# The delta loop's logistic gates: one operation of ScalarE in place of a Tanh and a product of VectorE

## The chip, the cores and the metric

One core of a Trainium2 chip runs the whole program: TensorE (matrix products into eight banks of PSUM), VectorE, ScalarE and GpSimd for everything elementwise, SyncE for DMAs. Each engine works through its own list in order and meets the others by semaphores. The metric is the time of one execution in device microseconds; the runs shown are executions of the same program on the same data.

## The reference, cut to what matters

Two layers of attention and experts on x of 32 x 256 x 128. Only the first one's attention (the "delta loop") is touched:

```
qkvz = x @ W_in;  q, k, v, z = split(qkvz)
qkv  = silu(causal_conv4(concat(q, k, v)))       # 16 heads of 64, silu(u) = u * logistic(u)
q = l2norm(q) * 64**-0.5;  k = l2norm(k)         # eps 1e-6 inside the root
# per token:  S *= exp(g);  S += k (v - k S) * beta;  o = q S
y = norm_w * o * rsqrt(mean(o*o) + 1e-6) * silu(z)
x = x + y @ W_o
```

## The kernel before

The loop handles 64 steps, each of 64 tokens of two sequences side by side (128 rows). Four steps make a pair of sequences; the first of the four has no state to carry in, the other 48 steps have. `U` = 8 steps are written out in the loop's body, which runs eight times. Within a step the triangular system of 64 tokens is solved by doubling: levels `l` = 1 to 5, each in two halves `G` of eight heads. Of each half TensorE makes `a` (VectorE masks it into `yb`), `t` (ScalarE copies it to `T`) and `tt` (ScalarE copies it to `TT`). Between them stand the corrections r1 to r4 and o, whose banks VectorE empties into `rb`, `X` and `o`, and, wherever TensorE would wait, pieces of the next projections: four taps each of `k0 k1 v0 v1` (the convolution folded into the weights) and one each of the gates `z0 z1`.

The order on each engine is written by hand, one function per engine. Banks go round in named rings. `proj` has two banks, so in its order `v1 z0 z1 k0 k1 v0` each name needs the bank of the one two before: z0 that of v0, z1 that of v1. `fill` on TensorE waits until that one is done.

Before the change every projection goes through two engines. ScalarE's `tanh_of` (L1248) writes tanh of half the value to `th`, and VectorE's `silu` (L1521) computes (th + 1) x value from the bank into `k2`, `v2` or `z2` and frees the bank. That is twice the silu of the value or of half of it; the weights of v are halved ahead, so that v comes out right, and the doubled k, q and z are made good by 4e-6 in the norms and by 0.5 in the output weights. The queries go the same way: GpSimd's convolution (L1414, L1419) fills `qa`, ScalarE writes `qt`, VectorE's `silu_q` (L1532) multiplies. After the loop's last step `U` only the tail of solving and output is run.

At the end of a step (`decayed`): ScalarE takes the exponential of the decay (`ex`, L1290), copies the turned keys (`kqT`, L1225) and the queries (L1306, L1307), TensorE makes the key products (L1010), turns the scaled z (L979) and projects it out (L991). GpSimd multiplies z by o (L1441), k by the decay (L1475), and makes the root for the scale of z.

Of the kernel before, what the change touches and what calls it, by code (L numbers as in the profile page):

```python
# [20 lines left out]
P = 128  # L21
TPB = 2
# [239 lines left out]
def delta_weights(ctx, nc, W_in, conv_w, wc):  # L262


    parts = 4
    n = 2 * KV // parts
    win = ctx.enter_context(nc.sbuf_tensor("win_stage", [P, 2, n], F32))
    cw = ctx.enter_context(nc.sbuf_tensor("cw_stage", [P, 2, n, TAPS], F32))
    loaded = [ctx.enter_context(nc.semaphore(f"cw_loaded{i}")) for i in range(2)]
    used = ctx.enter_context(nc.semaphore("cw_used"))  # L270
    halved = ctx.enter_context(nc.semaphore("win_halved"))
# [12 lines left out]
    def sync(sp):  # L284
        for k in range(2, parts):
            sp.wait_ge(used, TAPS * (k - 1))
            load(sp, k)

    def gpsimd(pool):
        half = 0  # L290
        for k in range(parts):
            pool.wait_ge(loaded[k % 2], 32 * (k // 2 + 1))
            if k * n >= KV:
                pool.tensor_scalar(win[:, k % 2, :], win[:, k % 2, :], 0.5, None, ALU.mult).then_inc(halved, 1)
                half += 1
                pool.wait_ge(halved, half)
# [429 lines left out]
def delta_attention(nc, c, w, x_all, mr, gates, decay_rows, turns, sendings):  # L726
# [43 lines left out]
    with ExitStack() as ctx:  # L770
        def sb(name, shape, dt=F32):
            return ctx.enter_context(nc.sbuf_tensor(name, shape, dt))
# [10 lines left out]
        th = sb("th", [P, 2, 512])  # L783
# [44 lines left out]
        th_ready = signal("th_ready", proj.uses.per)  # L828
# [4 lines left out]
        qt_ready = signal("qt_ready", 2 * U)  # L833
# [385 lines left out]
        def _(act):  # L1219
            start_signals(act, actb.done, hT_ready, th_ready, sq_k, sq_q, qt_ready, q_ready, sq_o, mb_ready, rhsb_ready)  # L1220
# [19 lines left out]
            th_seen = [0]  # L1240

            def tanh_of(b, ch):
                n = th_seen[0]
                th_seen[0] += 1
                assert proj.uses.all[n] == ch
                act.wait_ge(proj.full.sem, proj.full.at(b, n + 1))
                act.wait_ge(proj.done.sem, proj.done.at(b, n + 1 - 2))
                nc.scalar.activation(th[:, n % 2, :], proj.banks[n % 2][:, :], ACT.Tanh,  # L1248
                                     scale=1.0 if ch[0] == "v" else 0.5).then_inc(th_ready.sem, 1)
# [7 lines left out]
            def tanh_q(b, f):  # L1257
                for half in range(2):
                    act.wait_ge(qa_ready.sem, qa_ready.at(b, 2 * f + half + 1))
                    act.wait_ge(qs_ready.sem, qs_ready.at(b, 2 * f))  # L1260
                    nc.scalar.activation(qt[:, 4 * half:4 * half + 4, :], qa[:, 4 * half:4 * half + 4, :], ACT.Tanh,
                                         scale=0.5).then_inc(qt_ready.sem, 1)
# [21 lines left out]
            def decayed(b, t):  # L1284
# [15 lines left out]
                tanh_of(b, "k0")  # L1300
# [7 lines left out]
                tanh_of(b, "k1")  # L1308
# [29 lines left out]
            for ch in KK:  # L1338
                tanh_of(0, ch)
            squares_k(0, -1)  # L1340
            h_to_sbuf(0, 1, "h1", kept=False)
            tanh_q(0, 0)
# [5 lines left out]
            with act.Fori(0, turns) as b:  # L1348
                for t in range(U):
                    right_side(b, t)  # L1350
                    squares_k(b, t)
                    tanh_of(b, "v0")
                    for l in range(1, LEVELS):
                        if l < LEVELS - 1:
                            for G in range(2):
                                columns(b, f"t.{l}.{G}", group(T, G), l, left)
                        if l == 4:
                            tanh_of(b, "z0")
                            h_to_sbuf(b, t + 2, "h")
# [12 lines left out]
            b, t = turns - 1, U  # L1372
            right_side(b, t)
            tanh_of(b, "v0")
            tanh_of(b, "z0")
            tanh_of(b, "z1")
# [5 lines left out]
        def _(pool):  # L1382
# [42 lines left out]
            def rsqrt_k(b, f):  # L1425
                lone_wait(pool, ss_k.sem, ss_k.at(b, f + 1), pool_passed)
                chain(b, pool.tensor_scalar(rs[:, f % TPB, 1, :], ss[:, 1, :], 4e-6, None, ALU.add))
                pool.tensor_tensor(rs[:, f % TPB, 1, :], rs[:, f % TPB, 1, :], c["halves"][:, 0:H0], ALU.pow
                                   ).then_inc(rs_ready.sem, 1)

            def keep_q(b, t):

                lone_wait(pool, dveb.done.sem, dveb.done.at(b, dveb.uses.at(t, "sq") if t >= 0 else 1), pool_passed)
                pool.tensor_scalar(rs[:, (t + 1) % TPB, 0, :], ss[:, 0, :], 1e-6 * D0, 1e-6 * D0 * 4e-6, ALU.mult, ALU.add
                                   ).then_inc(q_kept.sem, 1)
# [65 lines left out]
        def _(dve):  # L1501
            start_signals(dve, proj.done, dveb.done, h_ready, ss_k, ss_o, k_ready, rhs_ready, ks_ready, yo_ready, qs_ready,
                          tt_ready)
# [11 lines left out]
            def silu(b, ch, dst):  # L1515
                n = proj.emptied
                proj.emptied += 1
                assert proj.uses.all[n] == ch
                dst = dst[:, int(ch[1]) * 8:int(ch[1]) * 8 + 8, :].rearrange("p h d -> p (h d)")
                dve.wait_ge(th_ready.sem, th_ready.at(b, n + 1))  # L1520
# [6 lines left out]

            def silu_q(b, f):
                for half in range(2):
                    v = qa[:, 4 * half:4 * half + 4, :]  # L1530
                    dve.wait_ge(qt_ready.sem, qt_ready.at(b, 2 * f + half + 1))
                    dve.scalar_tensor_tensor(v, qt[:, 4 * half:4 * half + 4, :], 1.0, v, ALU.add, ALU.mult  # L1532
                                             ).then_inc(qs_ready.sem, 1)
# [29 lines left out]
            def decayed(b, t):  # L1563
                actb.was_done(dve, b, t, "k.1")
                if t % STEPS != STEPS - 2:
                    dve.wait_ge(*kd_of(b, t + 1))
                silu(b, "k0", k2)
# [14 lines left out]
                silu(b, "k1", k2)  # L1582
# [45 lines left out]
            for ch in KK:  # L1628
                silu(0, ch, k2)
            sum_squares_k(0, 0)  # L1630
            silu_q(0, 0)
# [5 lines left out]
            with dve.Fori(0, turns) as b:  # L1637
                for t in range(U):
# [6 lines left out]
                    for l in range(1, LEVELS):  # L1645
                        step = f"r{l}" if l < 5 else "o"
                        for G in range(2):
# [14 lines left out]
                            if (l, G) == (LEVELS - 1, 0):  # L1662
                                silu(b, "z0", z2)
                            if (l, G) == (LEVELS - 1, 1):
                                silu_q(b, t + 1)
# [3 lines left out]
                                silu(b, "z1", z2)  # L1669
# [14 lines left out]
                    if goes_on(t):  # L1684
# [6 lines left out]
                        dveb.was_done(dve, b, t, "ks.1")  # L1691
                        dve.tensor_tensor(v2[:, :, :], v2[:, :, :], X[:, :, :], ALU.subtract
# [13 lines left out]
            silu(b, "v0", v2)  # L1706
            silu(b, "z0", z2)
            silu(b, "z1", z2)
# [1736 lines left out]
def delta_stage(nc, c, x_all, a, tiles, sendings):  # L3445
    with ExitStack() as ctx:
# [19 lines left out]
        with ExitStack() as early:  # L3466
# [8 lines left out]
            with ExitStack() as s:  # L3475
# [16 lines left out]
                def vector(dve):  # L3492
                    dve.wait_ge(rest, 16 * len(pairs))
                    dve.tensor_scalar(wo[:, :, :], wo[:, :, :], nw[:, :], 0.5, ALU.mult, ALU.mult).then_inc(scaled, 1)
# [83 lines left out]
```

## Time and profile before

| what | value |
|---|---|
| median of three runs | 5913.27 us (5898.34, 5913.27, 5915.76) |
| profiled execution, first to last instruction | 5889.4 us |
| its own time | not shown beside the span; the three runs lie 8.9, 23.9 and 26.4 us above the span |
| busy over the span | TensorE 5116.8 us (87%), VectorE 3572.9 (61%), ScalarE 2858.6 (49%), GpSimd 2687.1 (46%) |
| granted TensorE clock, mean | 0.935 |
| ScalarE's Tanh of projections (L1248) | 391 times, mean 595 ns |
| ScalarE's Tanh of queries (L1261) | 130 times, mean 622 ns |
| table loads in the whole program | 3 of 1283 ns |

The page cuts the span in 40 slices. In slices 2 to 23 TensorE is busy in nine tenths or more: that is the delta loop. Behind it the experts and the second layer show less even shares. Times in the rows below are microseconds from the span's start. A row in brackets tells how long the engine was idle before it and who released it.

### The profile page before, as it was taken

What the parts mean: (1) busy time and instruction counts of PE and PEld (TensorE: products, weight loads), DVE (VectorE), ACT (ScalarE), POOL (GpSimd) and SP (SyncE); (2) the same over time, 40 slices, a digit from 0 to 9 for tenths busy, and PEclk for the clock granted to TensorE, in tenths of its full rate; (3) what the DMA queues carried; (4) which work ended last, traced back from release to release, by engine and by line L of the source; (5) the groups of instructions that cost most, each with busy time, mean ns of one, the idle gap of its engine ahead of it and who ended that gap; (6) DMA issues with size and microseconds to landing.
All of it is one profiled execution on the core that took longest, in us unless ns stands there. A gap on an engine that the chain in (4) does not pass through costs nothing. (4 is left out here: it accounts for less than half of the span.)

```text
span 5889.4 us, 206293 instructions
## 1 busy us (share of the span) xinstructions
PE 5116.8 (87%) x78381; PEld 3850.7 (65%) x78382; DVE 3572.9 (61%) x6984; ACT 2858.6 (49%) x5746; POOL 2687.1 (46%) x3045
## 2 busy tenths in 40 slices
PE   4899999999999999999999876689997999995596
PEld 3666666666676666666666644556665666664596
DVE  6666666666666666666666655544445666664444
ACT  1555555555555555555555412433332545551275
POOL 5766666666666666666666533410002000005553
PEclk9999999999999999999999978899998999995598
DMA  4000000000000000000000012200000000001124
GB/s 114 21 25 26 25 25 24 23 25 26 25 25 25 25 26 25 25 26 25 25 26 25 18 40 55 84 1 0 0 0 3 1 0 0 0 0 55 42 70 131
DMA packets 126316, 167.38 MB, mean 28 GB/s; under 512 B 33016, under 2 KB 110880, under 8 KB 123052
## 3 DMA queue, kind: packets, MB, share of 16 engines
q1 hardware_dynamic: 94924, 123.07, 6.9%
q0 software_dynamic: 14080, 26.64, 1.3%
q10 hardware_dynamic: 16640, 8.39, 0.7%
q8 instruction: 460, 7.54, 0.5%
q14 instruction: 212, 1.74, 0.1%
HBM read 118.84 MB, written 105.69 MB: 38 GB/s over the span
## 5 line engine op out<-in xcount | busy, mean ns | idle before, releaser
L942 PE MATMUL bank<-wc,shifted 128*128 128x512 f32 (+1 forms) x2344 | 1070.5, 577 | 11.4 <-issue 8.1
L942 PEld LDWEIGHTS bank<-wc,shifted 128*128 128x128 f32 x2344 | 409.8, 197 | 297.7 <-issue 284.9
L1332 ACT ACTIVATE TT<-bank 128x512 bf16<-128x512 f32 x640 | 367.6, 594 | 361.3 <-PE bank L1068 248.0
L1419 POOL TENSOR_TENSOR qa<-qa,qt 128x512 f32<-128x512 f32 x390 | 487.6, 1272 | 34.8 <-POOL qt L1414 34.8
L1097 PE MATMUL bank<-X,kqe 64*64 64x64 f32 x12480 | 447.3, 221 | 41.6 <-DVE rb L1604 19.5
L1414 POOL TENSOR_TENSOR qt<-qp,cq 128x256 f32<-128x256 f32 x780 | 459.2, 620 | 23.2 <-POOL qa L1419 23.2
L1097 PEld LDWEIGHTS bank<-X,kqe 64*64 64x64 f32 x12480 | 399.6, 135 | 88.0 <-issue 78.2
L1650 DVE TENSOR_TENSOR yb<-bank,masks 128x512 bf16<-128x512 f32 x512 | 351.9, 687 | 162.8 <-PE bank L1049 162.8
L1332 ACT ACTIVATE T<-bank 128x512 bf16<-128x512 f32 x512 | 287.1, 595 | 252.3 <-PE bank L1061 250.3
L3295 DVE TENSOR_REDUCE mxp_full<-bank_full 128x2 f32<-128x512 f32 x524 | 325.6, 685 | 111.4 <-PE bank_full L3044 111.4
L1806 POOL IOTA ids_l1m<- 128x128 int32 x1 | 0.2, 245 | 761.5 <-ACTq L146 761.5
L1049 PEld LDWEIGHTS bank<-T,mTb 128*128 128x128 bf16 x5120 | 202.6, 97 | 211.6 <-ACT T L1332 81.1
L1441 POOL TENSOR_TENSOR z<-z,o_rows 128x1024 f32<-128x1024 f32 x66 | 155.9, 2362 | 390.8 <-DVE z L1521 390.8
L1455 POOL TENSOR_SCALAR_AFFINE_SELECT kqe<-kqe 128x512 f32<-128x512 f32 x260 | 171.5, 660 | 325.1 <-DVE kqe L1577 295.8
L3213 ACT ACTIVATE pr_full<-bank_full 128x512 f32<-128x512 f32 x516 | 266.4, 603 | 97.6 <-PE bank_full L3073 97.6
L1049 PE MATMUL bank<-T,mTb 128*128 128x64 bf16 x5120 | 259.0, 194 | 48.0 <-ACT T L1332 48.0
L2806 POOL MEMSET ob<- 128x128 f32 x1 | 0.2, 204 | 655.8 <-POOLq L2919 655.8
L1604 DVE TENSOR_TENSOR rb<-v,bank 128x512 bf16<-128x512 f32 x260 | 178.2, 685 | 116.7 <-PE bank L1097 116.7
L1248 ACT ACTIVATE th<-bank 128x512 f32<-128x512 f32 x391 | 232.6, 595 | 25.8 <-PE bank L942 13.3
L3292 DVE TENSOR_REDUCE mxp_win<-bank_win 128x4 f32<-128x508 f32 x264 | 163.0, 681 | 110.2 <-PE bank_win L3035 110.2
L1414 POOL TENSOR_TENSOR qa<-qp,cq 128x256 f32<-128x256 f32 x260 | 153.5, 621 | 162.4 <-DVE TT L1592 158.7
L1592 DVE TENSOR_TENSOR TT<-mTb,mask 64x1024 bf16<-64x1024 bf16 x130 | 101.4, 780 | 204.3 <-ACT mTb L1297 202.2
(547 smaller groups left out, 12800.1 us busy)
## 6 DMA issues: line engine op xcount, KB each, us to landing
sent_l0f<-blank_l0f SPq DMA_DIRECT2D x64, 528.0 KB
sent_l1m<-blank_l1m SPq DMA_DIRECT2D x64, 528.0 KB
xin<-sent_l1m SPq DMA_DIRECT2D x139, 66.0 KB
taken_l1m<-back_l1m SPq DMA_DIRECT2D x16, 512.0 KB, 8.6
xin<-sent_l0f SPq DMA_DIRECT2D x75, 66.0 KB, 1.8
x_sb<-in_L_attn_x_dram SPq DMA_DIRECT2D x32, 128.0 KB, 2.8
cw_stage<-in_L_attn_conv_w_dram SPq DMA_DIRECT2D x4, 1024.0 KB, 6.3
x_rows<-x_sb ACTq DMA_DIRECT2D x8, 512.0 KB, 11.6
```

What stands on the lines that cost most here:

```text
L942: mm = pe.matmul(bk[:, cols], src[:, j, :], w["wc"][:, j, at * 512 + cols.start:at * 512 + cols.stop], start=(j == 0), stop=(j == TAPS - 1 ...
L1049: mm = pe.matmul(bk[:, i * HALF:(i + 1) * HALF], mTb[:, hh, :], left(T[:, hh, :], l), start=True, stop=True)
L1097: mm = pe.matmul(bk[of(s), i * D0:(i + 1) * D0], a[of(s), hh, :], X[of(s), hh, :], start=True, stop=True)
L1248: nc.scalar.activation(th[:, n % 2, :], proj.banks[n % 2][:, :], ACT.Tanh, scale=1.0 if ch[0] == "v" else 0.5).then_inc(th_ready.sem, 1)
L1332: nc.scalar.activation(dst, bk[:, :].rearrange("p (h a u) -> p h a u", h=8, u=1 << l), ACT.Copy).then_inc(actb.done.sem, 1)
L1414: ins = pool.tensor_tensor((qt if n else qa)[:, H, of(s)], qp[:, H, at:at + BS], tap, ALU.mult)
L1419: ins = pool.tensor_tensor(qa[:, H, :], qa[:, H, :], qt[:, H, :], ALU.add)
L1455: pool.affine_select(out=v, in_=v, compare_op=ALU.not_equal, fill=1.0, base=-s * BS, pattern=[[0, HALF_H], [-1, BS]], channel_multiplier=1 ...
L1604: ins = dve.tensor_tensor(rb[:, hs, :], v2[:, hs, :], bk, ALU.subtract)
L1650: dve.tensor_tensor(group(yb, G), bk[:, :].rearrange("p (a n) -> p a n", n=HALF), c["masks"][:, l, :].unsqueeze(1).to_broadcast([P, 8, HAL ...
L3213: nc.scalar.activation(pr[0:KEYS, u % 2, i, :], bk[0:KEYS, :], ACT.Exp, scale=SCALE).then_inc(st.done.sem, 1)
L3295: dve.tensor_reduce(mxp[:, 2 * first:2 * first + 2, at], bk[:, :].rearrange("p (s k) -> p s k", s=2), AX, ALU.max).then_inc(sc.done.sem, 1)
```

## The change

Tanh and product become one `ACT.Silu` on ScalarE, straight from the bank into `k2`, `v2`, `z2`, and in place on `qa` for the queries. ScalarE now frees the banks of `proj` and signals `qs_ready`. `th`, `qt`'s use for it, the halvings and the factor 4 of the norms go. Some of the operations stand elsewhere: v0 behind a wait for r3.1 (whose reading of the old v must be over) and between `T` and `TT` of level three, v1 behind `TT` of level three, k0 and k1 together behind the queries' copies.

```diff
-            def tanh_of(b, ch):
-                n = th_seen[0]
...
-                nc.scalar.activation(th[:, n % 2, :], proj.banks[n % 2][:, :], ACT.Tanh,
-                                     scale=1.0 if ch[0] == "v" else 0.5).then_inc(th_ready.sem, 1)
+            def silu(b, ch, dst):
+                bk = proj.empty(act, b, ch)
+                half = int(ch[1]) * 8
+                nc.scalar.activation(dst[:, half:half + 8, :].rearrange("p h d -> p (h d)"), bk[:, :], ACT.Silu
+                                     ).then_inc(proj.done.sem, 1)
...
-            def tanh_q(b, f):
+            def silu_q(b, f):
                 for half in range(2):
+                    v = qa[:, 4 * half:4 * half + 4, :]
                     act.wait_ge(qa_ready.sem, qa_ready.at(b, 2 * f + half + 1))
-                    act.wait_ge(qs_ready.sem, qs_ready.at(b, 2 * f))
...
+                    nc.scalar.activation(v, v, ACT.Silu).then_inc(qs_ready.sem, 1)
...
-                tanh_of(b, "k0")
                 decay(0)
                 decay(1)
...
-                tanh_of(b, "k1")
+                if t % STEPS != STEPS - 2:
+                    act.wait_ge(*kd_of(b, t + 1))
+                silu(b, "k0", k2)
+                silu(b, "k1", k2)
                 query_rows(b, 0)
...
-                    tanh_of(b, "v0")
                     for l in range(1, LEVELS):
...
                         if l == 4:
-                            tanh_of(b, "z0")
+                            silu(b, "z0", z2)
                             h_to_sbuf(b, t + 2, "h")
+                        if l == 3:
+                            dveb.was_done(act, b, t, "r3.1")
+                            silu(b, "v0", v2)
                         for G in range(2):
                             columns(b, f"tt.{l}.{G}", group(TT[t % 2], G), l, right)
-                        if l == 2:
-                            tanh_of(b, "v1")
+                        if l == 3:
+                            silu(b, "v1", v2)
+                            silu_q(b, t + 1)
                         if l == 4:
-                            tanh_of(b, "z1")
+                            silu(b, "z1", z2)
                             squares_q(b, t + 1)
-                        if l == 3:
-                            tanh_q(b, t + 1)
...
-            def silu(b, ch, dst):
...
-                dve.scalar_tensor_tensor(dst, th[:, n % 2, :], 1.0, proj.banks[n % 2][:, :], ALU.add, ALU.mult
-                                         ).then_inc(proj.done.sem, 1)
...
-                    dve.scalar_tensor_tensor(v, qt[:, 4 * half:4 * half + 4, :], 1.0, v, ALU.add, ALU.mult
-                                             ).then_inc(qs_ready.sem, 1)
...
                             if (l, G) == (LEVELS - 1, 1):
-                                silu_q(b, t + 1)
                                 odd_columns()
...
-                        if l == 3:
-                            dveb.was_done(dve, b, t, "r3.1")
-                            silu(b, "v0", v2)
-                            silu(b, "v1", v2)
```

ScalarE's list in levels three and four of a step, before (`bank` 0 and 1 are those of the projections; `T` and `TT` rows of 64x8 are level three, of 32x16 level four):

```order
L1332 ACTIVATE T<-bank4 128x64x8 [waits to_act_full]
L1332 ACTIVATE T<-bank5 128x64x8 [waits to_act_full]
L1332 ACTIVATE TT0<-bank2 128x64x8 [waits to_act_full]
L1332 ACTIVATE TT0<-bank3 128x64x8 [waits to_act_full]
L1261 ACTIVATE qt<-qa 128x512 [waits qs_ready]
L1261 ACTIVATE qt<-qa 128x512 [waits qs_ready,qa_ready]
L1332 ACTIVATE T<-bank4 128x32x16 [waits to_act_full]
L1332 ACTIVATE T<-bank5 128x32x16 [waits to_act_full]
L1248 ACTIVATE th<-bank0 128x512 [waits proj_done,proj_full]
```

And the same stretch of ScalarE's list now:

```order
L1319 ACTIVATE T<-bank4 128x64x8 [waits to_act_full]
L1319 ACTIVATE T<-bank5 128x64x8 [waits to_act_full]
L1234 ACTIVATE v2<-bank0 128x512 [waits proj_full]
L1319 ACTIVATE TT0<-bank2 128x64x8 [waits to_act_full]
L1319 ACTIVATE TT0<-bank3 128x64x8 [waits to_act_full]
L1234 ACTIVATE v2<-bank1 128x512 [waits proj_full]
L1247 ACTIVATE qa<-qa 128x512 [waits qa_ready]
L1319 ACTIVATE T<-bank4 128x32x16 [waits to_act_full]
L1319 ACTIVATE T<-bank5 128x32x16 [waits to_act_full]
L1234 ACTIVATE z2<-bank0 128x512 [waits proj_full]
```

v0 and v1 now stand among the copies that TensorE reads next, v1 behind the second `TT` copy; their Tanhs stood earlier, at the start of the step and behind level two.

ScalarE's list at the end of a step, from the squares of o to the keys of the step after next, now (before, no table load stood here, and the Tanhs of k0 and k1 stood ahead of `ex` and behind the queries' copies):

```order
L1267 ACTIVATE sqT<-o_rows 128x1024 [waits to_dve_full]
L1275 ACT_TABLE_LOAD
L1275 ACTIVATE ex<-bank3 128x512 [waits to_dve_done]
...
L1216 ACTIVATE kqT<-bank5 128x4x128 [waits to_act_full]
...
L1290 ACTIVATE kqT<-qa 128x4x128 [waits qs_ready]
L1291 ACTIVATE kqT<-qa 128x4x128
L1234 ACT_TABLE_LOAD
L1234 ACTIVATE k2<-bank0 128x512 [waits proj_full]
L1234 ACTIVATE k2<-bank1 128x512 [waits proj_full]
```

Two loads of ScalarE's function table stand in every step that had none: one ahead of `ex`, one ahead of k0.

## Rows read from the trace of the kernel before

**Rows 1.** Busy time by engine over the loop, with its columns.
```profile
core 0: us, PE busy (x) PEld busy (x) DVE busy (x) ACT busy (x) POOL busy (x), PEclk, DMA share, GB/s
178.00:3372.00 3194.00, 3016.93 (x51274) 2211.92 (x51272) 2119.07 (x3169) 1823.33 (x3274) 2045.40 (x2275) 0.99 0.08 25
```

**Rows 2.** TensorE's waits over the loop: total, times, longest.
```profile
PE bank L1097 <- DVE rb L1604: 19.5, 64, 0.3
PE bank L979 <- DVE z L1554: 18.1, 16, 1.1
PE bank L1097 <- DVE o_rows L1608: 14.8, 48, 0.3
PE bank L1061 <- DVE yb L1650: 14.2, 64, 0.2
```

**Rows 3.** TensorE in time, level four, step that carries: start, us.
```profile
2032.07 1.11 PE L969 MATMUL bank<-wz,x_sb 128*128 128x512 f32 x2
...
2033.13 0.41 PE L1049 MATMUL bank<-T,mTb 128*128 128x64 bf16 x8
...
2033.96 0.68 PE L969 MATMUL bank<-wz,x_sb 128*128 128x256 f32 x2
...
2035.98 0.41 PE L1049 MATMUL bank<-T,mTb 128*128 128x64 bf16 x8 [0.30 <-ACT T L1332]
```

**Rows 4.** VectorE in time, same levels.
```profile
2030.37 0.69 DVE L1604 TENSOR_TENSOR rb<-v,bank 128x512 bf16<-128x512 f32 x1 [0.73 <-PE bank L1097]
2031.18 1.28 DVE L1521 SCALAR_TENSOR_TENSOR v<-th,bank 128x512 f32<-128x512 f32 x2
```

**Rows 5.** ScalarE in time, same levels.
```profile
2030.71 1.08 ACT L1332 ACTIVATE T<-bank 128x512 bf16<-128x512 f32 x2 [0.71 <-PE bank L1061]
...
2033.80 0.60 ACT L1332 ACTIVATE TT<-bank 128x512 bf16<-128x512 f32 x1 [1.17 <-PE bank L1068]
2034.30 1.14 ACT L1261 ACTIVATE qt<-qa 128x512 f32<-128x512 f32 x2
2035.34 1.07 ACT L1332 ACTIVATE T<-bank 128x512 bf16<-128x512 f32 x2
```

**Rows 6.** ScalarE in time, a table load ahead of the loop.
```profile
101.55 1.06 ACT L496 ACTIVATE gate_tmp<-gate_tmp 128x1024 f32<-128x1024 f32 x1 [2.25 <-DVE gate_tmp L552]
102.63 1.28 ACT L498 ACT_TABLE_LOAD   x1
103.92 1.06 ACT L498 ACTIVATE gate_tmp<-gate_tmp 128x1024 f32<-128x1024 f32 x1
```

**Rows 7.** ScalarE in time, turned keys of a step that carries.
```profile
2052.81 1.09 ACT L1225 ACTIVATE kqT<-bank 128x512 f32<-128x512 f32 x2 [3.05 <-PE bank L979]
```

**Rows 8.** End of a first step: ScalarE, TensorE, GpSimd, VectorE.
```profile
2000.57 1.08 ACT L1290 ACTIVATE ex<-bank 128x512 f32<-128x512 f32 x2
...
2002.99 0.66 ACT L1307 ACTIVATE kqT<-qa 128x512 f32<-128x512 f32 x1
...
2003.89 1.10 PE L1010 MATMUL bank<-kqT 64*64 64x128 f32 x32
...
2007.23 1.09 PE L979 MATMUL bank<-ident,z 128*128 128x128 f32 x8 [1.12 <-DVE z L1554]
...
2008.44 1.10 PE L1010 MATMUL bank<-kqT 64*64 64x128 f32 x32
...
1997.66 2.36 POOL L1441 TENSOR_TENSOR z<-z,o_rows 128x1024 f32<-128x1024 f32 x1 [6.76 <-DVE z L1521]
1999.98 1.90 POOL L1475 TENSOR_TENSOR kd<-k,gate_dec_all 128x1024 f32<-128x1024 f32 x1
...
2000.22 1.22 DVE L1549 TENSOR_REDUCE ss<-sqT 128x16 f32<-128x1024 f32 x1 [0.92 <-ACT sqT L1282]
```

**Rows 9.** TensorE in time, the last step's tail.
```profile
3367.39 1.13 PE L969 MATMUL bank<-wz,x_sb 128*128 128x512 f32 x2 [1.38 <-DVE v L1521]
```

**Rows 10.** Two stretches of 3 us, columns as in rows 1.
```profile
2005.00:2008.00 3.00, 1.88 (x15) 1.69 (x16) 2.15 (x3) 0.87 (x3) 0.95 (x2) 1.00 0.01 3
2097.00:2100.00 3.00, 3.00 (x68) 2.06 (x67) 3.00 (x5) 2.49 (x4) 0.27 (x1) 0.61 0.04 10
```

More of the change, by code:

```diff
@@ L270, in delta_weights @@
     used = ctx.enter_context(nc.semaphore("cw_used"))
-    halved = ctx.enter_context(nc.semaphore("win_halved"))
     flat = conv_w.rearrange("(o c) i j -> o (c i j)", o=1)
@@ L289, in gpsimd @@
     def gpsimd(pool):
-        half = 0
         for k in range(parts):
             pool.wait_ge(loaded[k % 2], 32 * (k // 2 + 1))
[L293 to L296, printed above, removed]
             for j in range(TAPS):
@@ L782, in delta_attention @@
         blank = sb("blank_lead", [P, NB, LEAD])
-        th = sb("th", [P, 2, 512])
         qp = sb("qp", [P, PAIRS, NB * (LEAD + BS)])
@@ L827, in delta_attention @@
         kept_ready = signal("kept_ready", U)
-        th_ready = signal("th_ready", proj.uses.per)
         sq_k = signal("sq_k", U)
@@ L832, in delta_attention @@
         qa_ready = signal("qa_ready", 2 * U)
-        qt_ready = signal("qt_ready", 2 * U)
         qs_ready = signal("qs_ready", 2 * U)
@@ L1219, in _ @@
         def _(act):
-            start_signals(act, actb.done, hT_ready, th_ready, sq_k, sq_q, qt_ready, q_ready, sq_o, mb_ready, rhsb_ready)
+            start_signals(act, actb.done, proj.done, hT_ready, sq_k, sq_q, qs_ready, q_ready, sq_o, mb_ready, rhsb_ready)
             act.wait_ge(zeroed, 1)
@@ L1238, in h_to_sbuf @@
                                      ACT.Copy).then_inc(actb.done.sem, 1)
-            th_seen = [0]
-            def tanh_of(b, ch):
-                n = th_seen[0]
[L1244 to L1247, printed above, removed]
-                nc.scalar.activation(th[:, n % 2, :], proj.banks[n % 2][:, :], ACT.Tanh,
-                                     scale=1.0 if ch[0] == "v" else 0.5).then_inc(th_ready.sem, 1)
+            def silu(b, ch, dst):
[3 more added lines that the diff above has]
+                                     ).then_inc(proj.done.sem, 1)
             def query_rows(b, i):
@@ L1255, in query_rows @@
                                      ).then_inc(actb.done.sem, 1)
-            def tanh_q(b, f):
+            def silu_q(b, f):
                 for half in range(2):
+                    v = qa[:, 4 * half:4 * half + 4, :]
                     act.wait_ge(qa_ready.sem, qa_ready.at(b, 2 * f + half + 1))
-                    act.wait_ge(qs_ready.sem, qs_ready.at(b, 2 * f))
-                    nc.scalar.activation(qt[:, 4 * half:4 * half + 4, :], qa[:, 4 * half:4 * half + 4, :], ACT.Tanh,
-                                         scale=0.5).then_inc(qt_ready.sem, 1)
+                    nc.scalar.activation(v, v, ACT.Silu).then_inc(qs_ready.sem, 1)
             def squares_q(b, f):
@@ L1338, in _ @@
             for ch in KK:
-                tanh_of(0, ch)
+                silu(0, ch, k2)
             squares_k(0, -1)
             h_to_sbuf(0, 1, "h1", kept=False)
-            tanh_q(0, 0)
+            silu_q(0, 0)
             squares_q(0, 0)
@@ L1373, in _ @@
             right_side(b, t)
-            tanh_of(b, "v0")
-            tanh_of(b, "z0")
-            tanh_of(b, "z1")
+            dveb.was_done(act, b, t, "r3.1")
+            silu(b, "v0", v2)
+            silu(b, "z0", z2)
+            silu(b, "z1", z2)
             squares_o(b, t)
@@ L1426, in rsqrt_k @@
                 lone_wait(pool, ss_k.sem, ss_k.at(b, f + 1), pool_passed)
-                chain(b, pool.tensor_scalar(rs[:, f % TPB, 1, :], ss[:, 1, :], 4e-6, None, ALU.add))
+                chain(b, pool.tensor_scalar(rs[:, f % TPB, 1, :], ss[:, 1, :], 1e-6, None, ALU.add))
                 pool.tensor_tensor(rs[:, f % TPB, 1, :], rs[:, f % TPB, 1, :], c["halves"][:, 0:H0], ALU.pow
@@ L1433, in keep_q @@
                 lone_wait(pool, dveb.done.sem, dveb.done.at(b, dveb.uses.at(t, "sq") if t >= 0 else 1), pool_passed)
-                pool.tensor_scalar(rs[:, (t + 1) % TPB, 0, :], ss[:, 0, :], 1e-6 * D0, 1e-6 * D0 * 4e-6, ALU.mult, ALU.add
+                pool.tensor_scalar(rs[:, (t + 1) % TPB, 0, :], ss[:, 0, :], 1e-6 * D0, 1e-6 * D0 * 1e-6, ALU.mult, ALU.add
                                    ).then_inc(q_kept.sem, 1)
@@ L1501, in _ @@
         def _(dve):
-            start_signals(dve, proj.done, dveb.done, h_ready, ss_k, ss_o, k_ready, rhs_ready, ks_ready, yo_ready, qs_ready,
-                          tt_ready)
+            start_signals(dve, dveb.done, h_ready, ss_k, ss_o, k_ready, rhs_ready, ks_ready, yo_ready, tt_ready)
             dve.wait_ge(zeroed, 1)
@@ L1513, in norm_h @@
                                   ALU.subtract, ALU.mult).then_inc(h_ready.sem, 1)
-            def silu(b, ch, dst):
[L1516 to L1520, printed above, removed]
-                dve.scalar_tensor_tensor(dst, th[:, n % 2, :], 1.0, proj.banks[n % 2][:, :], ALU.add, ALU.mult
-                                         ).then_inc(proj.done.sem, 1)
             def sum_squares_k(b, f):
@@ L1526, in sum_squares_k @@
                 dve.tensor_reduce(ss[:, 1, :], sq[:, :, :], AX, ALU.add).then_inc(ss_k.sem, 1)
[L1528 to L1531, printed above, removed]
-                    dve.scalar_tensor_tensor(v, qt[:, 4 * half:4 * half + 4, :], 1.0, v, ALU.add, ALU.mult
-                                             ).then_inc(qs_ready.sem, 1)
             def squares_by_token(b, f):
@@ L1563, in decayed @@
             def decayed(b, t):
[L1564 to L1567, printed above, removed]
                 scale_z(b, t)
@@ L1581, in decayed @@
                 product(1)
-                silu(b, "k1", k2)
                 product(2)
@@ L1627, in _ @@
             dve.wait_ge(zeroed, 2)
-            for ch in KK:
-                silu(0, ch, k2)
             sum_squares_k(0, 0)
-            silu_q(0, 0)
             squares_by_token(0, 0)
@@ L1661, in _ @@
                                 sum_squares_k(b, t + 1)
-                            if (l, G) == (LEVELS - 1, 0):
-                                silu(b, "z0", z2)
                             if (l, G) == (LEVELS - 1, 1):
-                                silu_q(b, t + 1)
                                 odd_columns()
@@ L1668, in _ @@
                                     scale_k(b, t)
-                                silu(b, "z1", z2)
-                        if l == 3:
-                            dveb.was_done(dve, b, t, "r3.1")
-                            silu(b, "v0", v2)
-                            silu(b, "v1", v2)
                     if goes_on(t):
@@ L1691, in _ @@
                         dveb.was_done(dve, b, t, "ks.1")
+                        proj.was_done(dve, b, t, "v1")
                         dve.tensor_tensor(v2[:, :, :], v2[:, :, :], X[:, :, :], ALU.subtract
@@ L1705, in _ @@
                 correct(b, t, step, 1)
-            silu(b, "v0", v2)
-            silu(b, "z0", z2)
-            silu(b, "z1", z2)
             sum_squares_o(b, t)
@@ L3493, in vector @@
                     dve.wait_ge(rest, 16 * len(pairs))
-                    dve.tensor_scalar(wo[:, :, :], wo[:, :, :], nw[:, :], 0.5, ALU.mult, ALU.mult).then_inc(scaled, 1)
+                    dve.tensor_scalar(wo[:, :, :], wo[:, :, :], nw[:, :], None, ALU.mult).then_inc(scaled, 1)
                     dve.wait_ge(scaled, 1)
```

## The prediction

> **What bounds the kernel now.** I read the loop's stretch first. In the 3194 us of the delta loop TensorE's matmuls are busy for 3017, VectorE for 2119, ScalarE for 1823, GpSimd for 2045 [rows 1]. TensorE is the bound, at 94%, and each of the 64 steps lasts about 50 us. So VectorE's time is worth nothing by itself, and an edit counts by what it does to TensorE's waits. Next the list of TensorE's waits in the loop: they are few and short, each at one fixed place of a step: 0.2 to 0.3 us three times behind VectorE [rows 2], 0.30 us behind ScalarE's T copy of level four [rows 3], and 1.1 us behind z in 16 of the 64 steps [rows 2]. Then the timelines of one step, engine by engine, at the places where the change puts new work. The reader is to see there how much air ScalarE has between its copies: near none in levels three and four, 3 us before the turned keys.
>
> **What is removed.** VectorE loses eight products a step, six from a bank and two of queries, at 0.68 us or less each [rows 4], together some 5 us of 50. ScalarE keeps its count: a Silu for a Tanh on the same shape. No Silu is in this trace; Tanh and the copies of a bank take 0.59 to 0.60 us, and two in a row start 0.50 us apart [rows 5]. The bounds for a Silu are that 0.60 and, for a function that needs two passes of the engine, twice it; I take 0.60, the nearest row. The weights' halving on GpSimd and the factor in the output weights go too, before the loop, where GpSimd is ahead of its readers: nothing.
>
> **What is added: two table loads a step.** Exp for the decay and Silu share no table here, so one load stands ahead of ex and one ahead of k0. The trace has a load between two activations: the one before starts at 101.55, the load at 102.63, the one after at 103.92 [rows 6]. Without the load the third would start some 0.96 later than the first (1.06 less the overlap of 0.1), so a load costs 2.37 - 0.96 = 1.41 us of ScalarE. Two a step make 180 us in the loop, and ScalarE's 1823 becomes 2003 of 3194: no bound, so the places decide.
>
> The load before Silu k0 stands behind the copies of the queries, which release the products of TensorE; behind it come only k0, k1, the raw query rows and the turned y, none wanted by TensorE within 2 us. Nothing. The load before ex takes the place of a Tanh (0.5 us of pitch), so ex and what follows it come 0.93 us later. In the 48 steps that carry a state, ScalarE then idles 3.05 us until the turned keys come [rows 7]: hidden. In the 16 first steps of a sequence pair there is no such air: ex at 2000.57, the last query copy at 2002.99 ending 2003.65, and TensorE's key products at 2003.89 right behind it [rows 8]. There the 0.93 reaches TensorE. But further on it waits 1.12 us for z at 2007.23, and z becomes free of its old cause: GpSimd's product of z and o (2.36 us) no longer waits for VectorE's last product, so the keys' decay at 1999.98 starts earlier, and the chain to the scaled z is bound by the sum of squares that ends at 2001.44 instead of by 2001.88. It comes 0.44 earlier. Counted from its own shift, TensorE reaches the turning of z at 2006.11 + 0.93 = 2007.04 and finds it ready (2007.23 - 0.44 = 2006.79): 0.19 gained. The second products waited for VectorE until 2008.44; now 2007.04 + 0.97 (1.09 less the overlap) = 2008.01 and VectorE's pair some 0.4 earlier: 0.43 gained in all. So a first step gains 0.43 us here in spite of the load.
>
> A page of the Trainium skill ("ScalarE: Activation LUTs", section "What ACT_TABLE_LOAD costs") puts every switch of set at 1283 ns of load and some 1380 of drain, 2.66 us in all. The trace has the 1.28 us, and the activation behind it starts 0.01 us later [rows 6], so the drain isn't seen here. By the page the loads would be 1.25 us dearer than by the trace; that is my second rival below.
>
> **What is moved: v0, v1 and z.** This is the term that counts. The bank of v0 takes the gate z0, that of v1 takes z1 (two banks in turn). Before, VectorE emptied both right behind r3.1, from 2031.18 to 2032.46 [rows 4], just ahead of TensorE's gate matmuls at 2032.07 and 2033.96 [rows 3]. Now:
> - v0 stands on ScalarE behind the two T copies of level three, two in a pair from 2030.71 to 2031.79 [rows 5], the second from 2031.20. Silu v0 starts at 2031.70 and ends at 2032.30, and TensorE goes on at 2032.35 (0.05 later, as from T's copy of 2035.34 to its matmul at 2035.98): 0.28 us late.
> - z0's matmuls take 1.06, so level four's second half starts at 2033.41 instead of 2033.13, and the second copy of TT, which hangs on it, at 2034.08 instead of 2033.80. Only then comes Silu v1: 2034.58 to 2035.18. TensorE could take z1 at about 2034.13 (the old 0.1 behind VectorE's X goes) and gets it at 2035.23: a new wait of 1.1 us; against 2033.96 it is 1.27 late.
> - Two Silus of queries (two Tanhs start 1.04 before T: 2034.30 to 2035.34) let T of level four start at about 2036.2, so its matmul could run at 2036.85. TensorE's own work between z1 and there is 2035.98 - 0.30 - 2033.96 = 1.72 us at most, 1.65 by the usual overlap, from 2035.23: about 2036.88 instead of 2035.98. The old wait of 0.30 there is swallowed. 0.90 us late, and no air follows in which it is made good: TensorE runs through.
>
> The h copy behind z0 comes some 0.2 later and is wanted 0.9 later: nothing; z1's Silu likewise.
>
> **The sum.** 48 steps x 0.90 = 43.2; 16 steps x (0.90 - 0.43) = 7.5. At the end of the loop z1's matmuls waited 1.38 us for VectorE's v [rows 9] and a product of 0.69 followed; both go: -2.1. One load more stands in a later stage, at most 1.4, where ScalarE waits for TensorE: 0. Together +48.6, say +48 us, on a span of 5889.4. The median of the three runs is 5913.3, 23.9 above the span; the difference carries over: 5961 us. Bounds: were v1's new wait hidden half, 64 x 0.45 = 29 less; were a Silu twice its 0.60, the Silus of v0, v1 and the queries would each push TensorE by up to 0.6, 64 x 1.5 = +96.
>
> **The rivals.**
> 1. *Dearer loads.* The mechanism: the engine empties before and fills after a load, which these rows hide because nothing waited just then. 1.25 more a load reaches TensorE in the 16 first steps alone (the 3.05 us of air hold in the others): +20, 5981 us. By the page named above it is this. For it: only one load in the trace has work on both sides. Against: that one is clean.
> 2. *The clock.* TensorE's granted clock drops to its lower level (1.2 of 2.4 GHz) for some stretches: 2097 to 2100 has 0.61 in the mean [rows 10]. Over the loop the mean is 0.99 [rows 1]: 1% of the clock, that is 2% of the time at half, 64 us in which up to 32 us are lost. New waits move when that happens. If all of it goes, 48 - 32 = +16: 5929. If it is doubled, +80: 5993. For: a wait of 1.1 us is new. Against: at the old wait of 1.12 us in the first step, 2005 to 2008, the clock is 1.00 [rows 10].
> 3. *VectorE was the pacer (the other side).* TensorE waits in the loop for rb 19.5, o 14.8, yb 14.2 and z 18.1 us [rows 2], 66.6 in all, while VectorE loses 5 us of work a step. If these waits came from VectorE's queue, they would all go: 48 - 67 = -19, 5894 us. It decides if over 48 of the 66.6 us go. Against: VectorE starts those operations within 0.1 us of the matmul that they read (rb at 2030.37 [rows 4]); the waits are its latency, not its queue. Only z's part has queueing in it, and that is counted.
> 4. *v1 costs nothing*, as the copy of TT comes earlier than I place it: only the 0.28 stays, inside the old 0.30. Then -16 x 0.43 - 2.1 = -9: 5904, too little to be told from no change. Against: the order on ScalarE is fixed.
>
> **Chances.** Forecast 0.65 (5946 to 5973). Dearer loads 0.10. Clock down 0.06, clock up 0.07. Other side 0.04. v1 for nothing 0.08. A run of this kernel is told from no change at about 0.3%, 18 us. Slower: 0.65 + 0.10 + 0.07 and half of the clock down, 0.03, with 0.02 of rival four's upper part: 0.87. Same: 0.03 of the clock, 0.06 of rival four: 0.09. Faster: 0.04. The range of eight in ten reaches from 5936, near the milder clock case, to 5990, the dearer loads with some of the clock.
>
> **What would show it.** Right: the first gate matmul of level four after 0.3 us idle behind ScalarE's v, the one of z1 after about 1.1; the T wait of level five gone; in first steps a wait of about 0.9 before the key products and none before z's turning; loads of 1.28 us some 130 times; the loop some 50 us longer; VectorE down by about 340 us with nothing for it. Wrong: no wait at the gate matmuls, TensorE waiting for the turned keys in carried steps, or Silu far from 0.60 us.

## The result and the profile after

The changed kernel's median is 5920.6 us in 20 runs (5906.7 to 5950.5), that of the kernel before in 20 runs is 5901.3 (5875.0 to 5915.8): a ratio of 1.0041, 95% interval 1.0028 to 1.0054. It is slower, as forecast, but by about half of the 0.8% forecast, and 5920.6 lies below the range. A second measurement, told below, gave 1.0065 (1.0046 to 1.0084).

To read these medians, one must know what sets the executions of one kernel apart: the granted clock of TensorE. The higher the mean granted clock of an execution, the shorter its time; the changed kernel's first 20 go from 5950.5 us at 0.931 to 5906.7 at 0.941. All executions on record with the same mean clock, in us (for the kernel before, the clock is on record for the executions beside the experiments, on two chips, and not for those of the first comparison):

| mean granted clock | kernel before | changed kernel |
|---|---|---|
| 0.935 | 5887.6, 5890.1, 5892.3 | 5930.3, 5931.1, 5934.3, 5936.2, 5937.2 |
| 0.938 | 5875.7, 5875.9 | 5909.6, 5909.9, 5915.3, 5916.0, 5918.6, 5919.2, 5919.4 |

At the same clock the changed kernel is some 40 us slower. The medians lie less far apart (19.3 us here, 35.6 in the second measurement), since the changed kernel's executions were granted more clock: 0.9375 in the median of the first 20 and 0.935 in the next seven, against 0.933 and 0.934 for the kernel before in 18 and 11.

The busy times of the whole program and of the loop, from the page and from one stretch (columns as in rows 1; the loop ends later now):

```profile
PE 5098.1 (86%) x78381; PEld 3854.0 (65%) x78382; DVE 3302.1 (56%) x6463; ACT 3012.7 (51%) x5878; POOL 2718.2 (46%) x3043
```

```profile
178.00:3410.00 3232.00, 3012.17 (x51275) 2223.40 (x51273) 1849.50 (x2654) 1972.40 (x3403) 2081.02 (x2275) 0.99 0.07 25
```

VectorE's loop has gone from 2119 to 1850 us, ScalarE's from 1823 to 1972, and TensorE's matmuls from 3017 to 3012 of a longer loop [rows 1]. TensorE is still the bound. Its waits in the loop, longest in total first:

```profile
PE bank L960 <- ACT v L1234: 60.2, 64, 0.9
PE bank L1040 <- ACT T L1319: 29.2, 64, 0.5
PE bank L1001 <- ACT kqT L1291: 28.0, 64, 1.1
PE bank L1088 <- DVE rb L1571: 19.5, 64, 0.3
PE bank L1088 <- DVE o_rows L1575: 14.8, 48, 0.3
PE bank L1052 <- DVE yb L1614: 14.3, 64, 0.2
```

Two lines of the kernel before, over its loop:

```profile
PE bank L1049 <- ACT T L1332: 48.0, 128, 0.5
PE bank L1010 <- ACT kqT L1307: 11.9, 48, 0.3
```

The first line of the changed kernel is new: 64 waits before the gate's matmuls, 0.9 us each, released by ScalarE's Silu of v. The waits on VectorE for rb, o and yb are what they were [rows 2]. The line of T was in two places per step and is in one now. The one before the key products (L1001) has grown from 11.9 to 28.0 us, and z's 18.1 us are gone from the list.

TensorE in level four of a step that carries, the same place as [rows 3]:

```profile
1853.45 0.41 PE L1040 MATMUL bank<-T,mTb 128*128 128x64 bf16 x8 [0.46 <-ACT T L1319]
...
1854.42 1.13 PE L960 MATMUL bank<-wz,x_sb 128*128 128x512 f32 x2
1855.39 0.40 PE L1040 MATMUL bank<-T,mTb 128*128 128x64 bf16 x8
...
1857.19 0.70 PE L960 MATMUL bank<-wz,x_sb 128*128 128x256 f32 x2 [0.94 <-ACT v L1234]
...
1858.34 0.60 PE L960 MATMUL bank<-wz,x_sb 128*128 128x256 f32 x2
1858.81 0.41 PE L1040 MATMUL bank<-T,mTb 128*128 128x64 bf16 x8
```

And ScalarE beside it, as in [rows 5]:

```profile
1852.80 1.08 ACT L1319 ACTIVATE T<-bank 128x512 bf16<-128x512 f32 x2 [1.20 <-PE bank L1052]
1853.77 0.60 ACT L1234 ACTIVATE v<-bank 128x512 f32<-128x512 f32 x1
1854.24 0.62 ACT L1319 ACTIVATE TT<-bank 128x512 bf16<-128x512 f32 x1
1856.05 0.60 ACT L1319 ACTIVATE TT<-bank 128x512 bf16<-128x512 f32 x1 [1.19 <-PE bank L1059]
1856.55 0.59 ACT L1234 ACTIVATE v<-bank 128x512 f32<-128x512 f32 x1
1857.02 1.15 ACT L1247 ACTIVATE qa<-qa 128x512 f32<-128x512 f32 x2
1858.16 1.08 ACT L1319 ACTIVATE T<-bank 128x512 bf16<-128x512 f32 x2
```

Silu v0 starts at 1853.77 behind the two T copies, and z0's matmuls follow at 1854.42. The second copy of TT is at 1856.05, Silu v1 only then, at 1856.55, and TensorE, which could have gone on at 1856.25, waits 0.94 us until 1857.19. T of level four starts behind the queries' Silus, at 1858.16, and its matmul runs at 1858.81, with no wait. Counted from level four's first matmul this join comes 5.36 us later (1858.81 - 1853.45); before it was 4.62 (2035.98 - 2031.36). The step lost 0.74 us here. The rows of before that [rows 3] leaves out:

```profile
2031.36 0.41 PE L1049 MATMUL bank<-T,mTb 128*128 128x64 bf16 x8 [0.46 <-ACT T L1332]
...
2035.08 0.60 PE L969 MATMUL bank<-wz,x_sb 128*128 128x256 f32 x2
```

The length of a step, from one start of level zero's matmuls to the next, is the measure that I use below. It repeats to 0.02 us in each trace, but for two kinds of step: those in which the clock fell to its lower level, each 1.1 us or so longer, and the seven that end a turn of the loop's body, where TensorE waits for nothing that the profile shows (8.1 us in all before, 8.5 now).

| | carried step | first step | steps with a lower clock | loop ends at | rest behind it |
|---|---|---|---|---|---|
| before | 49.74 | 46.53 | 27 | 3384.6 | 2504.8 |
| changed | 50.49 | 46.93 | 26 | 3423.4 | 2493.9 |

"Loop ends at" is the first statistics of the next stage. In the changed kernel:

```profile
3423.39 2.80 DVE L201 BATCH_NORM_STATS2 stats_l0f<-x_sb 128x6 f32<-128x128 f32 x14 [0.33 <-PEq L764]
```

The loop is 38.8 us longer. 48 x 0.75 + 16 x 0.40 = 42.4, one clock fall less is -1.1, and the tail of the last step gives back about 2. What lies behind it is 10.9 us shorter; there the clock counts, as the last experiments show.

### The profile page after: what moved, and what is told of

Its sections match the earlier page's. It is cut to its first block and busy times, and to the rows that moved or that the text cites. A ratio compares the mean times of both kernels' runs of the same rounds, so it can differ in the third digit from the quotient of the medians.

```text
span 5917.3 us, 204916 instructions
## 1 busy us (share of the span) xinstructions
PE 5098.1 (86%) x78381; PEld 3854.0 (65%) x78382; DVE 3302.1 (56%) x6463; ACT 3012.7 (51%) x5878; POOL 2718.2 (46%) x3043
## 5 line engine op out<-in xcount | busy, mean ns | idle before, releaser
L1088 PE MATMUL bank<-X,kqe 64*64 64x64 f32 x12480 | 447.1, 221 | 41.6 <-DVE rb L1571 19.5
L1430 POOL TENSOR_TENSOR z<-z,o_rows 128x1024 f32<-128x1024 f32 x66 | 180.2, 2731 | 241.5 <-DVE o_rows L1575 168.9
L1040 PE MATMUL bank<-T,mTb 128*128 128x64 bf16 x5120 | 258.2, 193 | 29.2 <-ACT T L1319 29.2
L1545 DVE TENSOR_TENSOR kqe<-bank,ex 128x512 f32<-128x512 f32 x260 | 167.2, 684 | 129.3 <-PE bank L1001 129.2
L1282 ACT ACTIVATE mTb<-kqe 64x512 bf16<-64x512 f32 x260 | 163.4, 629 | 103.8 <-POOL kqe L1444 100.6
## 6 DMA issues: line engine op xcount, KB each, us to landing
x_rows<-x_sb ACTq DMA_DIRECT2D x8, 512.0 KB, 11.9
```

The costliest lines, as they stand in the source:

```text
L1040: mm = pe.matmul(bk[:, i * HALF:(i + 1) * HALF], mTb[:, hh, :], left(T[:, hh, :], l), start=True, stop=True)
L1088: mm = pe.matmul(bk[of(s), i * D0:(i + 1) * D0], a[of(s), hh, :], X[of(s), hh, :], start=True, stop=True)
L1430: pool.tensor_tensor(z2[:, :, :], z2[:, :, :], o[:, :, :], ALU.mult).then_inc(oz_ready.sem, 1)
```

## The experiments

Each of the following was run beside the kernel before, except where it says otherwise. The first four ran on one chip; there the kernel before had a median of 5894.7 us in 18 runs. The last three ran on another, where its median was 5899.2 in 11.

**The changed kernel again.**

> The changed kernel once more, for a second profile beside one of the kernel before on the same chip. Theory A (the loop is about 40 us longer, and what lies behind the loop differs by chance from execution to execution): the first wave of statistics behind the loop again starts 36 to 42 us later than before, the rest of the span differs from before's by anything between -15 and +15, and the ratio comes out at 1.004 to 1.008. Theory B (something of the change makes the later stages some 10 us faster): the rest is again 8 to 14 us shorter than the rest of before.

Measured: 5930.3 us, ratio 1.0065 (1.0046 to 1.0084). The steps are 50.49 and 46.94 us, 21 have a lower clock, the loop ends at 3417.4 (32.8 later than before's; the forecast of 36 to 42 missed by the five falls less than in the first profile), and the rest is 2483.6 us. So the loop's growth repeats, and the rest moves by 10 us in the same kernel. It is 21.2 us shorter than before's, outside A's 15 and beyond B's 14. B needs more executions of the kernel before (below).

**v1 ahead of the TT copies.**

```diff
                         if l == 3:
                             dveb.was_done(act, b, t, "r3.1")
                             silu(b, "v0", v2)
+                            silu(b, "v1", v2)
                         for G in range(2):
                             columns(b, f"tt.{l}.{G}", group(TT[t % 2], G), l, right)
                         if l == 3:
-                            silu(b, "v1", v2)
                             silu_q(b, t + 1)
```

> The changed kernel with one edit: Silu v1 stands right behind Silu v0, ahead of the two TT copies of level three. Theory A (the order on ScalarE holds back z1's bank): TensorE's wait of 0.94 us before z1 goes, only v0's of about 0.1 to 0.3 us stays, a carried step falls from 50.49 to about 49.8 us and a first step from 46.93 to about 46.2; 64 steps give about -45 us, ratio to before 0.997 to 1.001. Rival B (ScalarE as a whole is too full in levels three and four, so the delay moves on to TT or to T of level four): at most 15 us come back.

Measured: 5886.8 us, ratio 0.9995 (0.9981 to 1.0010), as fast as before. Steps of 49.91 and 46.35 us, 0.58 less each than in the changed kernel. TensorE's waits on ScalarE in the loop are now

```profile
PE bank L1040 <- ACT T L1319: 56.2, 128, 0.5
PE bank L1001 <- ACT kqT L1291: 27.8, 64, 1.0
```

The gate's wait of 60 us is gone from the list, and T's second place is back (56.2 in 128 instead of 29.2 in 64). The order on ScalarE was the cause: one instruction moved takes back 37 of the 42 us that the steps had lost. The loop ended at 3393.4, 24 to 30 us earlier than in the two profiles of the changed kernel and not the 64 x 0.58 = 37 that the steps give, since 33 steps had a lower clock instead of 26 and 21. Rival B is out.

**No table loads.** `ACT.Tanh` for `ACT.Silu` in both places; the gates, values and keys are then Tanhs and not Silus, all else stands as in the changed kernel.

> The changed kernel with Tanh wherever it has Silu (the values are then not those of the reference), so order, shapes and waits are the same and the 128 table loads of the loop go, since Tanh shares Exp's table. Theory A (the loads lie under waits for z's turning and for the turned keys): the wait before the key products falls from 28 to about 12 us in sum, but the one for z comes back in first steps, and the time stays within 5 us of the changed kernel's. Rival B (each load reaches TensorE in the 16 first steps with 1.0 us or more): 16 us or more less. Rival C (a Silu itself is dearer than a Tanh): the mean of its operations falls below the 0.60 us of the Silus.

Measured: 5927.9 us, ratio 1.0054 (1.0034 to 1.0074), against 1.0065 with the loads. Steps of 50.49 and 46.94 us, the same as with them. TensorE's waits for v, z and the queries' copies:

```profile
PE bank L960 <- ACT v L1234: 60.2, 64, 0.9
PE bank L970 <- DVE z L1526: 14.7, 16, 0.9
PE bank L1001 <- ACT kqT L1291: 12.2, 48, 0.4
```

The wait before the key products falls from 28.0 to 12.2, and z's comes back with 14.7 in 16 places: a first step waits for z if it doesn't wait for the loads. So 128 loads, 164 us of ScalarE, cost nothing here. A is right, B out. C is out too: with Tanh the operations take 598 to 604 ns, and with Silu

```profile
L1275 ACT ACT_TABLE_LOAD x64 | 82.1, 1283 | 1.1
L1234 ACT ACT_TABLE_LOAD x64 | 82.1, 1283 | 1.1
L1234 ACT ACTIVATE v<-bank 128x512 f32<-128x512 f32 x128 | 76.7, 599 | 0.0
```

599.

**v1 early and the queries late.**

```diff
                         if l == 4:
+                            silu_q(b, t + 1)
                             silu(b, "z0", z2)
...
                         if l == 3:
-                            silu_q(b, t + 1)
```

> As the kernel with v1 early, and the two Silus of queries stand behind the two T copies of level four instead of ahead of them. Theory A: TensorE's wait of 0.3 us before level five's first join goes as well, 64 x 0.3 = 19 us less than with v1 early alone; the h copy comes some 1.1 us later and is still in time; ratio to before 0.993 to 0.998. Rival B: the h copy comes too late for k0's taps and takes the gain back, the same time as with v1 early alone.

Measured: 5848.5 us, ratio 0.9925 (0.9905 to 0.9946), faster than both kernels. Steps of 49.36 and 45.80 us, and T has one place again:

```profile
PE bank L1040 <- ACT T L1319: 29.2, 64, 0.5
PE bank L1001 <- ACT kqT L1291: 28.1, 64, 1.1
```

A is right in its mechanism, and the gain was larger than forecast: 0.55 a step against 0.30, and a ratio just below the 0.993 to 0.998. The wait that the trace shows, 56.2 - 29.2 = 27 us in 64 places, is 0.42 each here, and without it the matmul starts 0.12 us before the end of the one ahead of it, in all 64 steps. A wait costs its idle time and this overlap: 0.54.

**The kernel before, twice more**, one execution each.

> The kernel before, unchanged, profiled again. Theory A (chance behind the loop): the rest of the span behind the loop, 2504.8 us in the first profile of this kernel against 2483.6 to 2493.9 in five profiles of changed ones, falls in that band or below 2500. Theory B (the change makes the later stages faster): it stays at 2500 to 2510.

> The same kernel once more, same question: by theory A the rest behind the loop differs from the other two profiles by some 5 to 15 us, by theory B all three agree within 5 us. The loop itself should end at 3384.6 within 8 us both ways, as the number of steps with a lower clock differs.

Measured: spans of 5883.2 and 5901.8 us. The steps are again 49.74 and 46.53, with 25 and 23 falls of the clock; the loop ends at 3385.6 and 3382.6, the rest is 2497.6 and 2519.2. So three executions of one kernel agree on the loop within 3 us and differ by 21.6 us behind it, more than the 10.9 us of the first pair of profiles. The difference goes with the clock. Behind the loop it stood at its lower level for 627 to 673 us in the three of before, and for 586 to 619 in the six other traces, whose rests are 2483.6 to 2493.9; a straight line through all nine gives 0.40 us of rest for each us at the lower level. By an estimate that is what half speed costs there: TensorE is busy for 2004.8 of 2504 us, 80%, and 0.8 x 0.5 = 0.40. One stretch shows it by itself: the experts, from 23 us behind the loop's end, have the same 748 matmuls of TensorE each time, and take 217 us at a mean granted clock of 0.78 in the second of these executions, 212 at 0.81 in the first profile of before, 199 at 0.85 in the second of the changed kernel.

All three rests of before lie above all six others, the next run's 2490.6 among them, which has neither Silu nor its tables. So it isn't the Silus, and B in its plain sense, that later stages have less to do, is out: TensorE has 26689 matmuls there in every trace. Why the clock fell less behind the other loops is not shown, and stays open.

**The queries late in the kernel before.** The same move without any Silu:

```diff
                         if l == 4:
+                            tanh_q(b, t + 1)
                             tanh_of(b, "z0")
...
-                        if l == 3:
-                            tanh_q(b, t + 1)
```

> The kernel before with one edit: ScalarE's two Tanhs of queries stand behind the T copies of level four instead of ahead of them; nothing of the Silu change. Theory A (the gain of that order is worth the same with or without Silu): TensorE's wait of 0.30 us before level five goes, 64 x 0.30 = 19 us less than before, ratio 0.996 to 0.998. Then the rest of the gain of the fastest variant, some 20 us or more, belongs to the Silus. Rival B: VectorE's products of the queries come late and take it back, ratio 1.000.

Measured: 5842.1 us, ratio 0.9912 (0.9892 to 0.9932), the lowest median of all, though its interval overlaps that of the variant with v1 early and the queries late. Steps of 49.33 and 46.12 us, 0.41 less each than before: 26 us. That is again the wait and its overlap: 0.30 us idle before, 0.12 of overlap now. The clock fell in 14 steps instead of 23 to 27, 10 us or more, and the rest is 2490.6 us. So of the 57 us between the medians less than half is the order's own; the rest goes with the clock, whose median is 0.9395 in these six executions and 0.934 in the 11 beside them. At 0.938 one took 5844.9 us and one of before 5875.9: 31 us. Three of TensorE's waits in its loop:

```profile
PE bank L1049 <- ACT T L1332: 29.2, 64, 0.5
PE bank L979 <- DVE z L1553: 27.2, 17, 9.0
PE bank L1097 <- DVE rb L1603: 19.5, 64, 0.3
```

T has one place, z's wait in the first steps is as it was (27.2 less one of 9.0 behind the loop), VectorE's are untouched. I had expected 19 us and that the Silus were worth another 20; the second is wrong. Step by step the Silu kernel with both moves is ahead by 16 x 0.32 in the first steps and behind by 48 x 0.03 in the others, 4 us better in all, and its eleven more falls of the clock (25 against 14) cost more than that. The faster variants owe what the steps gained to where the queries' activations stand, and the Silus add nothing that can be told from the clock's part.

## Why the prediction was wrong, point by point

**The bound** was right: TensorE, and VectorE's time is worth nothing. 270 us less of VectorE left its waits for rb, o and yb at 19.5, 14.8 and 14.3 us [rows 2]. The forecast had 340 us less; 35 of the 70 missing are an operation that got slower (last section).

**Price of a Silu**, 0.60 us taken and up to twice it bounded: 599 ns measured. How the upper bound comes to 1.5 us a step isn't derived (the four Silus at up to 0.6 more each would be 2.4), but nothing hung on it.

**The loads** were right in size and place. The load ahead of ex in a first step, with what hangs on it:

```profile
1821.54 1.06 ACT L1267 ACTIVATE sqT<-o_rows 128x1024 f32<-128x1024 f32 x1 [0.92 <-PE bank L953]
1822.61 1.28 ACT L1275 ACT_TABLE_LOAD   x1
1823.90 1.08 ACT L1275 ACTIVATE ex<-bank 128x512 f32<-128x512 f32 x2
1824.88 1.09 ACT L1216 ACTIVATE kqT<-bank 128x512 f32<-128x512 f32 x2
1825.83 0.65 ACT L1290 ACTIVATE kqT<-qa 128x512 f32<-128x512 f32 x1
1826.35 0.65 ACT L1291 ACTIVATE kqT<-qa 128x512 f32<-128x512 f32 x1
...
1827.23 1.10 PE L1001 MATMUL bank<-kqT 64*64 64x128 f32 x32 [0.98 <-ACT kqT L1291]
...
1829.31 1.09 PE L970 MATMUL bank<-ident,z 128*128 128x128 f32 x8
```

The load takes 1.28 us and ex starts 0.01 after it, 128 times over. This is the Trainium skill's 1283 ns ("ScalarE: Activation LUTs", "What ACT_TABLE_LOAD costs"), but not the 1380 ns of drain that the section adds: from the end of the sum's square at 1822.60 to ex at 1823.90 there are 1.30 us, so the measurement decides against 2.66. TensorE waits 0.98 us before the key products and none before z's turning at 1829.31, which GpSimd's earlier start had brought forward. Both as forecast; the rival of dearer loads is out (it stands first in the list, though the prediction announces it as the second).

**The moved Silus** were right in mechanism and mis-sized. The forecast had z1's matmuls 3.87 us behind level four's first (2035.23 - 2031.36) and the wait 1.1; measured are 3.74 and 0.94. v0 delayed z0's pair as forecast, 0.97 us behind the level's first matmul instead of 0.71, though so little of it is idle time that no wait of 0.3 is listed, as the signs said there would be. z0's pair took 0.97 us where I carried over the 1.06 of [rows 3]: in that row the next matmul's start (2033.13) was itself held, by VectorE's yb, whose bank it fills again. VectorE's products used to delay yb and no longer do; before, it ended at 2033.07, now 0.8 us ahead of the matmul of 1855.39:

```profile
2032.39 0.68 DVE L1650 TENSOR_TENSOR yb<-bank,masks 128x512 bf16<-128x512 f32 x1
```

```profile
1853.89 0.69 DVE L1614 TENSOR_TENSOR yb<-bank,masks 128x512 bf16<-128x512 f32 x1 [0.75 <-PE bank L1040]
```

With that the second half, TT's copy and v1 all come 0.1 earlier. The level's late start was 0.75 instead of 0.90 a step, a first step's 0.40 instead of 0.47: 42.4 instead of 50.7 us. With the tail and the clock the loop grew by 38.8 and 32.8 us in two profiles, and the sum said 48.6.

**The base** is the step that did most harm to the time itself. I added the difference to the median of three runs, 5913.3, though the profiled span was 23.9 us below it, and took the gap for time around the span. It was not: where span and time of one execution are both shown, they differ by 2 to 4 us (5917.3 and 5919.35). The profiled execution, at a mean clock of 0.935, then took some 5892 us (an estimate), as the others at that clock did (5887.6 to 5892.3); the three runs were slower ones, and over 20 runs the kernel before has 5901.3. From 5892 the forecast would have been 5941, and at 0.935 the changed kernel takes 5930.3 to 5937.2. So 21 of the 40 us by which 5961 missed are the base, 10 are the sum, and the others go with the clock, since the changed kernel's median execution was granted 0.9375.

**Behind the loop** the sum put nothing. It was 10.9 and 21.2 us shorter in the two profiles of the changed kernel, with 28 and 45 us less at the lower clock. This is why the medians show only 19 us of a loop that grew by 39. My range had nothing for it.

**The clock**, the second rival, was priced for the loop alone. There its falls neither vanished nor doubled: 26 steps against 27. But its share is real: between 14 and 33 steps in the variants, at 1.1 us each, and more behind the loop. The order of such small gains can hang on it.

**The other side** (VectorE as the pacer) and **v1 for nothing** are out by the unchanged waits and by the 60 us.

So the prediction's direction held, and it named the instruction that costs. Three steps failed: the 23.9 us added to the base as time around the span, the late start of a step taken as 0.90 us where it was 0.75, and the stretch behind the loop taken as unchanged. The difference was wrong by a factor of about two at first measurement and 1.2 at the second, in a forecast whose whole was 0.8%. That the second came so near is partly luck, as the clock's part was smaller in it.

## What to carry to other kernels

When an engine that is not the bound takes over the freeing of a bank, what counts is what stands ahead of it on that engine at the moment when the next filler is due; sum its place, not its busy time. Look at each short wait of the bounding engine that recurs every step: here one of 0.3 us, found while pricing the change, gave 0.41 a step when removed, since the overlap of two matmuls came back with it. Take the base from the profiled execution or from many runs: 20 executions of the same kernel here spread over 0.7%. And where a difference is as small as that, compare executions at the same granted clock, and stage by stage.

## What the runs showed of the hardware

An operation of VectorE that took 1.2 us before takes 3.4 us in the 16 first steps now. The scale of k, and the GpSimd product beside it:

```profile
1816.90 3.37 DVE L1515 TENSOR_TENSOR k<-k,rs 128x1024 f32<-128x1024 f32 x1
...
1816.44 2.74 POOL L1430 TENSOR_TENSOR z<-z,o_rows 128x1024 f32<-128x1024 f32 x1 [3.97 <-DVE o_rows L1575]
```

GpSimd's product of z and o used to wait for VectorE's last product. Now it starts at 1816.44, just ahead of VectorE's 1816.90, and both read two tensors of SBUF. VectorE's operation ends 1.09 us after GpSimd's: it did nearly all of its usual 1.22 us only when the other was through. The median over the loop stays 1.22 us but the mean rose from 1214 to 1754 ns. The Trainium skill has the rule ("SBUF — State Buffer", "SBUF: two separate sides"): a VectorE operation with two SBUF inputs and a GpSimd operation that reads SBUF share a pair of ports under an exclusive lock, and the one that comes second is blocked entirely. The trace of VectorE's operation agrees. GpSimd's own product takes 2.74 us instead of 2.36 in all 64 steps, also where no k stands beside it; each time it starts while VectorE copies T (1816.27 to 1817.00 here). Before, no copy stood beside it. No run here takes the copy away. It cost nothing only because the keys are turned at 1821.78, 1.5 us after the operation ends; I had counted GpSimd's earlier start as pure gain.
